# Segment sum of a two-layer graph network: two of the three bf16 parts of a message read as views of fp32 words

## The chip, the cores and the metric

The kernel runs on one core of a Trainium2 chip. The metric is the device time of one execution in microseconds. The kernel before takes 888.09 us, the median of three runs (888.04, 888.09 and 889.54).

## The reference

Two message-passing layers over the same 625 nodes and 20,625 edges (sorted by destination), with 256 features, in fp32. Each layer is added to its input and layer-normalised.

```python
# layer 0, edge_feat 256 wide
e = relu(edge_feat @ We1 + be1) @ We2 + be2          # 256 -> 512 -> 256
msg = relu(node_feat[src] + e)
out_h = segment_sum(msg, dst, num_segments=625)
out = relu(((1 + eps[0]) * node_feat + out_h) @ Wn1 + bn1) @ Wn2 + bn2

# layer 1, edge_attr 64 wide
ei = concatenate([x[src], edge_attr], axis=-1)
core = maximum(ei @ W1 + b1, 0) @ W2 + b2
gate = sigmoid(ei @ Wg + bg)
agg = segment_sum(gate * core, dst, num_segments=625)
out = layernorm(agg + x) * gamma + beta
```

## The kernel before, in words

Both layers walk the edges in 41 blocks of 512 (four tiles of 128 edges; the last block has two tiles). A block index `b` is processed by all engines in a software pipeline that each engine's program writes out by hand: `step(b)` (inside `run_steps`, with a loop of two steps per turn in the middle) works on blocks b, b-1 and b-2. Everything is double-buffered by the block's parity `q`; semaphores order the engines, and each engine's own order of work is the order of the lines of its `step`.

fp32 accuracy is kept by splitting operands. For the dense products an operand is split in a high and a low part (`hi` on ScalarE L390, `lo` on GpSimd L322, `hl_chunk` and `rl` on VectorE L873 and L1015), and TensorE makes three products for each. Layer 0 does the first product at L567 (`h_mm`) and the second at L583 (`z_mm`); layer 1 transposes the gathered rows (L701), adds the edge part (L707), makes the gate's product (L722) and the second product (L736, `c_tile`).

The message of a block, `mf` (128 edges by 4 tiles by 256 features, fp32), is formed by VectorE: `m0` (L880) adds the product and the gathered rows in layer 0, `m1` (L1024) multiplies the product and the gate in layer 1. Each works on a pair of tiles, 128x512. Then the message is split into three bf16 parts `mp[0]`, `mp[1]` and `mp[2]`, since the segment sum is a TensorE product of these parts with a 0/1 matrix of bf16 (`one_hot`, L838):

1. `part0` (ScalarE, L425) writes `mp[0]`, the message rounded to bf16, in layer 0 with the relu.
2. `rest` (VectorE, L889 in layer 0, L891 in layer 1) replaces `mf` by the message less `mp[0]`.
3. `part1` (ScalarE, L432) writes `mp[1]`, that remainder rounded to bf16.
4. `part2` (VectorE, L900) writes `mp[2]`, what is then left. In layer 1 the last tile of a block is done by GpSimd instead, in `part2_last` (L351).

`scatter` (TensorE, L551) multiplies: for two halves of the features, four tiles and three parts, 24 products in a block, each with a part's 128x128 as the stationary operand and 64 columns of the one-hot matrix as the moving one. `add_window` (VectorE, L859) adds the 64-node window to `acc`. The last blocks have keep-warm products (L602) between the second product and the scatter.

GpSimd gathers the rows of the source nodes by indirect DMA (L306, four in a block, after a small instruction `turn`, L304) and prepares the next indices (L294). In layer 1 its step is: the gather for block b+1, `part2_last` of block b-2, `lo` of block b+1. SyncE loads the edge features (L231, L239, L240).

The semaphores around the change: `mp0_done` (from L425), `rest_done` (L889, L891), `mp1_done` (L432), `mp2_done` (L900), `mp2_pool` (L351), `summed` (the last scatter product of a block). `part0` waits for `summed` of two blocks before, since `mp` is read by the scatter; `m1` waits for `mp2_pool`, since `mf` is read by part2_last:

```python
act.wait_ge(L[k]["summed"], b - 1)        # part0, ScalarE
dve.wait_ge(L[1]["mp2_pool"], b - 1)      # m1, VectorE
pe.wait_ge(S["mp2_done"], 2 * b + pairs_of(b))    # scatter, TensorE
```

Of the kernel before, what the change touches and what calls it, by code (L numbers as in the profile page):

```python
# [25 lines left out]
BF16 = mybir.dt.bfloat16  # L26
# [69 lines left out]
def gnn_two_layers(nc, x, xT, src, dst, dst_first, efT, eaT, We1, be1, We2, be2, Wn1, bn1, Wn2, bn2, eps,  # L96
                   W1, b1, W2, b2, Wg, bg, gamma, beta, out):
    with ExitStack() as ctx:
# [6 lines left out]
        def two(name):  # L105
# [75 lines left out]
        mp = [sb(f"mp_{n}", [P, 2, TPB, D], BF16) for n in range(3)]  # L181
# [16 lines left out]
              ("hi_done", "lo_done", "h_mm", "h_evac", "hl_done", "z_mm", "window_mm", "m_done", "mp0_done", "rest_done", "mp1_done", "mp2_done",  # L198
# [90 lines left out]
        def _(pool):  # L289
# [57 lines left out]
            def part2_last(b, q):  # L347

                pool.wait_ge(L[1]["mp1_done"], 2 * b + pairs_of(b))
                t = tiles_of(b) - 1  # L350
                nc.gpsimd.tensor_tensor(mp[2][:, q, t, :], mf[:, q, t, :], mp[1][:, q, t, :],  # L351
                                        ALU.subtract).then_inc(L[1]["mp2_pool"], 1)
# [26 lines left out]
        def _(act):  # L379
# [37 lines left out]
            def part0(k, b, q, c):  # L417

                tiles = slice(2 * c, 2 * c + 2)
                act.wait_ge(L[k]["m_done"], 2 * b + c + 1)  # L420
                if at_least(b, 2):
                    act.wait_ge(L[k]["summed"], b - 1)
                elif k == 1:
                    act.wait_ge(L[0]["summed"], NBLK)
                nc.scalar.activation(mp[0][:, q, tiles, :], mf[:, q, tiles, :],  # L425
                                     ACT.Relu if k == 0 else ACT.Copy).then_inc(L[k]["mp0_done"], 1)

            def part1(k, b, q, c):

                tiles = slice(2 * c, 2 * c + 2)  # L430
                act.wait_ge(L[k]["rest_done"], 2 * b + c + 1)
                nc.scalar.activation(mp[1][:, q, tiles, :], mf[:, q, tiles, :], ACT.Copy).then_inc(L[k]["mp1_done"], 1)  # L432

            def step0(b, half, q):
                second = inside(b - 2) and pairs_of(b - 2) == 2
                if second:
                    part0(0, b - 2, q, 1)
                if inside(b):
                    h_chunk(b, q, 0)
                if second:  # L440
                    part1(0, b - 2, q, 1)
                if inside(b):
                    for m in range(1, KH):
                        h_chunk(b, q, m)
                if inside(b - 1):
                    part0(0, b - 1, 1 - q, 0)
                if not isinstance(b, int) or b + 2 < NBLK:
                    hi(0, b + 2, half + 1, q, KD)
                if inside(b - 1):
                    part1(0, b - 1, 1 - q, 0)  # L450
# [53 lines left out]
            def step1(b, half, q):  # L504
                if inside(b):
                    rh(b, q, 0)
                if inside(b - 2) and pairs_of(b - 2) == 2:
                    part1(1, b - 2, q, 1)
# [6 lines left out]
                if inside(b - 1):  # L515
                    part0(1, b - 1, 1 - q, 0)
# [624 lines left out]
```

## Time and profile before

| | |
|---|---|
| median of three runs | 888.09 us (888.04 to 889.54) |
| the profiled execution | span 891.5 us; its own time is not shown apart from the span |
| TensorE busy | 837.0 us, 94% |
| VectorE busy | 644.1 us, 72% |
| ScalarE busy | 543.0 us, 61% |
| GpSimd busy | 578.7 us, 65% |
| mean granted TensorE clock | 0.979 of full speed |
| layer 0's blocks | about 19 to 511 us |
| layer 1's blocks | about 557 to 869 us |

PE is TensorE's products, PEld its loads of stationary operands (they overlap the products), DVE is VectorE, ACT ScalarE, POOL GpSimd. Times of a row are in microseconds from the start of the span, unless it says ns. A bracket at the end of a row is the idle time of the engine ahead of it and what ended it; "issue" is time in which the engine waited for nothing that the profile shows. L numbers are lines of the kernel before.

### The profile page before, as it was taken

How to read it: one execution, taken by the hardware profiler on the slowest of the kernel's cores; microseconds unless marked ns; L12 is line 12 of the kernel's file. 1: busy time of each engine (PE TensorE's matmuls, PEld its weight loads, DVE VectorE, ACT ScalarE, POOL GpSimd, SP SyncE). 2: the span in 40 equal slices, each digit the busy share in tenths (PEclk: the TensorE clock that was granted, in tenths of full speed). 3: DMA queues.
4: the chain of work that ended last, by engine and by line, in shares of the span. 5: the costliest groups of instructions: out<-in, count | busy, mean ns of one | idle time of the engine just before them, and what ended most of it. 6: DMA issues, size and time to landing. Idle time of an engine off the chain costs nothing.

```text
span 891.5 us, 20870 instructions
## 1 busy us (share of the span) xinstructions
PE 837.0 (94%) x7118; PEld 766.8 (86%) x7118; DVE 644.1 (72%) x1082; ACT 543.0 (61%) x894; POOL 578.7 (65%) x625
## 2 busy tenths in 40 slices
PE   6999999999999999999999989799999999999991
PEld 5899999999999999999999977688989999898980
DVE  5577776776666677666676643498888888888884
ACT  4477766666666666666667421466666666666661
POOL 3666666676666676666676103788888888888820
PEclk9999999999999999999999999799999999999997
DMA  5933333333223333223322003656656666666601
GB/s 154 268 109 95 95 94 94 94 88 88 74 79 94 94 89 87 75 79 94 94 81 67 20 3 96 186 158 175 186 167 183 185 184 177 173 176 172 178 26 31
DMA packets 45706, 103.93 MB, mean 117 GB/s; under 512 B 7981, under 2 KB 13593, under 8 KB 45674
## 3 DMA queue, kind: packets, MB, share of 16 engines
q0 software_dynamic: 20864, 63.89, 25.2%
q1 hardware_dynamic: 24378, 39.62, 15.0%
q8 instruction: 18, 0.29, 0.1%
q14 instruction: 14, 0.11, 0.0%
q10 hardware_dynamic: 432, 0.00, 0.0%
HBM read 100.93 MB, written 2.56 MB: 116 GB/s over the span
## 4 chain that ended last, share of the span: by engine, by line
PE 61%; POOL 17%; issue 10%; DMA 6%; DVE 3%; ACT 1%; POOLq 0%; SPq 0%; ACTq 0%; DVEq 0%
PE bank L583 26%; PE bank L567 25%; POOL xg L306 11%; DMA xg<-ptab,src_slot 5%; PE bank L551 4%; POOL xl L322 3%; POOL mp L351 1%; DMA be2b<-in_be 1%; PE bank L602 1%; PE bank L736 1%; PE bank L639 1%; PE bank L668 1%; POOL turn L304 1%; DMA ptab<-mf_gate 1%; POOL src_slot L294 1%
## 5 line engine op out<-in xcount | busy, mean ns | idle before, releaser
L322 POOL TENSOR_TENSOR xl<-raw,xh 128x1024 fp32r<-128x1024 f32 (+2 forms) x81 | 146.7, 1811 | 129.7 <-ACT xh L390 129.6
L425 ACT ACTIVATE mp<-mf_gate 128x512 bf16<-128x512 f32 x162 | 102.1, 631 | 198.4 <-DVE mf_gate L880 115.8
L306 POOL DMA_INDIRECT xg<-xtab,src_slot x162 | 184.3, 1138 | 43.4 <-issue 43.2
L306 POOL DMA_INDIRECT xg<-ptab,src_slot x162 | 163.3, 1008 | 44.1 <-issue 44.1
L583 PE MATMUL bank<-we_l,hh 128*128 128x256 f32 x648 | 183.4, 283 | 0.0
L583 PE MATMUL bank<-we_h,hh 128*128 128x256 f32 x648 | 183.2, 283 | 0.0
L583 PE MATMUL bank<-we_h,hl 128*128 128x256 f32 x648 | 183.2, 283 | 0.0
L873 DVE TENSOR_TENSOR hl<-hf,hh 128x512 fp32r<-128x512 f32 (+1 forms) x164 | 115.2, 703 | 73.2 <-ACT hf L415 73.2
L900 DVE TENSOR_TENSOR mp<-mf_gate,mp 128x512 bf16<-128x512 f32 (+1 forms) x162 | 151.6, 936 | 4.2 <-ACT mp L432 3.1
L567 PE MATMUL bank<-xh,we_h 128*128 128x512 f32 (+1 forms) x328 | 132.3, 403 | 8.0 <-issue 5.4
L412 ACT ACTIVATE hh<-bank,be1c 128x512 fp32r<-128x512 f32 (+1 forms) x164 | 112.4, 685 | 31.4 <-PE bank L567 31.4
L567 PE MATMUL bank<-xh,we_l 128*128 128x512 f32 (+1 forms) x328 | 128.2, 391 | 0.0
L567 PE MATMUL bank<-xl,we_h 128*128 128x512 f32 (+1 forms) x328 | 127.7, 389 | 0.0
L583 PEld LDWEIGHTS bank<-we_h,hh 128*128 128x128 f32 x648 | 124.2, 192 | 1.5
L583 PEld LDWEIGHTS bank<-we_l,hh 128*128 128x128 f32 x648 | 124.2, 192 | 1.5
L583 PEld LDWEIGHTS bank<-we_h,hl 128*128 128x128 f32 x648 | 124.2, 192 | 0.0
L432 ACT ACTIVATE mp<-mf_gate 128x512 bf16<-128x512 f32 x162 | 101.2, 625 | 29.9 <-DVE mf_gate L889 15.9
L415 ACT ACTIVATE hf<-bank,be1c 128x512 f32<-128x512 f32 (+1 forms) x164 | 112.4, 685 | 5.5 <-DVE hl L873 5.5
L736 PE MATMUL bank<-w_h,hh 128*128 128x256 f32 x324 | 91.8, 283 | 0.0
L736 PE MATMUL bank<-w_l,hh 128*128 128x256 f32 x324 | 91.6, 283 | 0.0
L736 PE MATMUL bank<-w_h,hl 128*128 128x256 f32 x324 | 91.6, 283 | 0.0
L880 DVE TENSOR_TENSOR mf_gate<-bank,xg 128x512 f32<-128x512 f32 x81 | 55.9, 690 | 42.7 <-PE bank L583 42.2
(120 smaller groups left out, 1664.6 us busy)
## 6 DMA issues: line engine op xcount, KB each, us to landing
raw<-in_efT SPq DMA_DIRECT2D x40, 512.0 KB, 4.0
raw<-in_eaT SPq DMA_DIRECT2D x80, 128.0 KB, 2.9
xg<-xtab,src_slot POOLq DMA_INDIRECT x162, 3.0
xg<-ptab,src_slot POOLq DMA_INDIRECT x162
ptab<-mf_gate SPq DMA_DIRECT2D x5, 250.0 KB
wn<-in_Wn SPq DMA_DIRECT2D x2, 512.0 KB
xn<-in_x SPq DMA_DIRECT2D x1, 625.0 KB
xtab<-yn SPq DMA_DIRECT2D x1, 625.0 KB
```

What stands on the lines that cost most here:

```text
L306: nc.gpsimd.indirect_dma_start(xg[:, q, t, 0:width], None, table, bass.IndirectOffsetOnAxis(ap=src_slot[:, q, t:t + 1].bitcast(U32), axis= ...
L322: nc.gpsimd.tensor_tensor(xl[:, q, 0:n, 0:e], raw[:, q, 0:n, 0:e], xh[:, q, 0:n, 0:e].bitcast(F32), ALU.subtract).then_inc(L[k]["lo_done"], 1)
L412: nc.scalar.activation(hh[:, q, m, 0:e], bank[m][:, 0:e], ACT.Relu, bias=be1c[:, m:m + 1])
L415: nc.scalar.activation(hf[:, m % 2, 0:e], bank[m][:, 0:e], ACT.Relu, bias=be1c[:, m:m + 1]).then_inc(L[0]["h_evac"], 1)
L425: nc.scalar.activation(mp[0][:, q, tiles, :], mf[:, q, tiles, :], ACT.Relu if k == 0 else ACT.Copy).then_inc(L[k]["mp0_done"], 1)
L432: nc.scalar.activation(mp[1][:, q, tiles, :], mf[:, q, tiles, :], ACT.Copy).then_inc(L[k]["mp1_done"], 1)
L567: mm = nc.tensor.matmul(bank[m][:, 0:e], we1[w][:, k, m * P:(m + 1) * P], v[:, q, k, 0:e], start=(n == 0), stop=(n == len(passes) - 1))
L583: mm = nc.tensor.matmul(bank[4 + c][:, (t % 2) * D:(t % 2 + 1) * D], v[:, q, k, t * P:(t + 1) * P], we2[w][:, k, :], start=(n == 0), stop= ...
L736: mm = nc.tensor.matmul(bank[4 + c][:, (t % 2) * D:(t % 2 + 1) * D], lhs, rhs, start=(n == 0), stop=(n == len(passes) - 1))
L873: nc.vector.tensor_tensor(hl[:, q, m, 0:e], hf[:, m % 2, 0:e], hh[:, q, m, 0:e].bitcast(F32), ALU.subtract).then_inc(L[0]["hl_done"], 1)
L880: nc.vector.tensor_tensor(mf[:, q, 2 * c:2 * c + 2, :], bank[4 + c][:, :].rearrange("p (t d) -> p t d", t=2), xg[:, q, 2 * c:2 * c + 2, 0: ...
L900: nc.vector.tensor_tensor(mp[2][:, q, tiles, :], mf[:, q, tiles, :], mp[1][:, q, tiles, :], ALU.subtract).then_inc(L[k]["mp2_done"], 1)
```

## The change

`mp[0]` and `mp[1]` are no longer written. A bf16 number is the upper half of an fp32 word, so `upper(words)` takes an fp32 tile as bf16 and keeps every second element: the message cut off (not rounded) to bf16. The remainder gets a tile of its own, `rf` (fp32), so `mf` stays as it is; the third part is `low` (bf16), the only one that is written. Line numbers in the diff are those of the kernel before.

```diff
@@ -178,7 +178,12 @@
-        mp = [sb(f"mp_{n}", [P, 2, TPB, D], BF16) for n in range(3)]
+        rf = sb("rf", [P, 2, TPB, D])
+        low = sb("low", [P, 2, TPB, D], BF16)
+
+        def upper(words):
+
+            return words.bitcast(BF16)[..., 1::2]
@@ -346,9 +351,13 @@
             def part2_last(b, q):
 
-                pool.wait_ge(L[1]["mp1_done"], 2 * b + pairs_of(b))
+                pool.wait_ge(L[1]["rest_done"], 2 * b + pairs_of(b))
+                if at_least(b, 2):
+                    pool.wait_ge(L[1]["summed"], b - 1)
+                else:
+                    pool.wait_ge(L[0]["summed"], NBLK)
                 t = tiles_of(b) - 1
-                nc.gpsimd.tensor_tensor(mp[2][:, q, t, :], mf[:, q, t, :], mp[1][:, q, t, :],
+                nc.gpsimd.tensor_tensor(low[:, q, t, :], rf[:, q, t, :], upper(rf[:, q, t, :]),
                                         ALU.subtract).then_inc(L[1]["mp2_pool"], 1)
@@ -414,40 +423,23 @@
-            def part0(k, b, q, c):
+            def relu(b, q, c):
 
                 tiles = slice(2 * c, 2 * c + 2)
-                act.wait_ge(L[k]["m_done"], 2 * b + c + 1)
-                if at_least(b, 2):
-                    act.wait_ge(L[k]["summed"], b - 1)
-                elif k == 1:
-                    act.wait_ge(L[0]["summed"], NBLK)
-                nc.scalar.activation(mp[0][:, q, tiles, :], mf[:, q, tiles, :],
-                                     ACT.Relu if k == 0 else ACT.Copy).then_inc(L[k]["mp0_done"], 1)
-
-            def part1(k, b, q, c):
-
-                tiles = slice(2 * c, 2 * c + 2)
-                act.wait_ge(L[k]["rest_done"], 2 * b + c + 1)
-                nc.scalar.activation(mp[1][:, q, tiles, :], mf[:, q, tiles, :], ACT.Copy).then_inc(L[k]["mp1_done"], 1)
+                act.wait_ge(L[0]["m_done"], 2 * b + c + 1)
+                nc.scalar.activation(mf[:, q, tiles, :], mf[:, q, tiles, :], ACT.Relu).then_inc(L[0]["relu_done"], 1)
 
             def step0(b, half, q):
                 second = inside(b - 2) and pairs_of(b - 2) == 2
                 if second:
-                    part0(0, b - 2, q, 1)
+                    relu(b - 2, q, 1)
                 if inside(b):
-                    h_chunk(b, q, 0)
-                if second:
-                    part1(0, b - 2, q, 1)
-                if inside(b):
-                    for m in range(1, KH):
+                    for m in range(KH):
                         h_chunk(b, q, m)
                 if inside(b - 1):
-                    part0(0, b - 1, 1 - q, 0)
+                    relu(b - 1, 1 - q, 0)
                 if not isinstance(b, int) or b + 2 < NBLK:
                     hi(0, b + 2, half + 1, q, KD)
-                if inside(b - 1):
-                    part1(0, b - 1, 1 - q, 0)
@@ -504,19 +496,12 @@
             def step1(b, half, q):
                 if inside(b):
                     rh(b, q, 0)
-                if inside(b - 2) and pairs_of(b - 2) == 2:
-                    part1(1, b - 2, q, 1)
                 if inside(b):
                     rh(b, q, 1)
                 if not isinstance(b, int) or b + 1 < NBLK:
                     hi(1, b + 1, half + (q == 1), 1 - q, 1)
                 if inside(b - 1):
                     gates(b - 1, 1 - q)
-                if inside(b - 1):
-                    part0(1, b - 1, 1 - q, 0)
-                    if pairs_of(b - 1) == 2:
-                        part0(1, b - 1, 1 - q, 1)
-                    part1(1, b - 1, 1 - q, 0)
@@ -540,17 +525,19 @@
...
                     for f in range(KD):
                         for t in range(tiles_of(b)):
-                            for part, m in enumerate(mp):
-                                mm = nc.tensor.matmul(bank[6 + u][:, f * WIN:(f + 1) * WIN], m[:, q, t, f * P:(f + 1) * P],
-                                                      onehot[:, u, t, :], start=(t == 0 and part == 0),
-                                                      stop=(t == tiles_of(b) - 1 and part == len(mp) - 1))
+                            cols = slice(f * P, (f + 1) * P)
+                            parts = (upper(mf[:, q, t, cols]), upper(rf[:, q, t, cols]), low[:, q, t, cols])
+                            for n, part in enumerate(parts):
+                                mm = nc.tensor.matmul(bank[6 + u][:, f * WIN:(f + 1) * WIN], part,
+                                                      onehot[:, u, t, :], start=(t == 0 and n == 0),
+                                                      stop=(t == tiles_of(b) - 1 and n == len(parts) - 1))
@@ -877,27 +864,25 @@
                 dve.wait_ge(L[0]["z_mm"], 2 * b + c + 1)
                 if c == 0:
                     dve.wait_ge(gathered[0][q], all_gathered(b, half))
+                    if at_least(b, 2):
+                        dve.wait_ge(L[0]["summed"], b - 1)
...
             def rest(k, b, q, c):
 
                 tiles = slice(2 * c, 2 * c + 2)
-                dve.wait_ge(L[k]["mp0_done"], 2 * b + c + 1)
+                dve.wait_ge(L[0]["relu_done"] if k == 0 else L[1]["m_done"], 2 * b + c + 1)
                 m = mf[:, q, tiles, :]
-                if k == 0:
-                    ins = nc.vector.scalar_tensor_tensor(out=m, in0=m, scalar=0.0, in1=mp[0][:, q, tiles, :], op0=ALU.max, op1=ALU.subtract)
-                else:
-                    ins = nc.vector.tensor_tensor(m, m, mp[0][:, q, tiles, :], ALU.subtract)
-                ins.then_inc(L[k]["rest_done"], 1)
+                nc.vector.tensor_tensor(rf[:, q, tiles, :], m, upper(m), ALU.subtract).then_inc(L[k]["rest_done"], 1)
 
             def part2(k, b, q, c):
 
                 tiles = slice(2 * c, 2 * c + 2)
-                dve.wait_ge(L[k]["mp1_done"], 2 * b + c + 1)
+                dve.wait_ge(L[k]["rest_done"], 2 * b + c + 1)
                 if k == 1 and c == pairs_of(b) - 1:
                     tiles = slice(2 * c, 2 * c + 1)
-                nc.vector.tensor_tensor(mp[2][:, q, tiles, :], mf[:, q, tiles, :], mp[1][:, q, tiles, :],
+                nc.vector.tensor_tensor(low[:, q, tiles, :], rf[:, q, tiles, :], upper(rf[:, q, tiles, :]),
                                         ALU.subtract).then_inc(L[k]["mp2_done"], 1)
@@ -1019,8 +1004,10 @@
 
                 dve.wait_ge(L[1]["z_mm"], 2 * b + c + 1)
                 dve.wait_ge(L[1]["gate_done"], b + 1)
-                if at_least(b, 2):
-                    dve.wait_ge(L[1]["mp2_pool"], b - 1)
+                if c == 0 and at_least(b, 2):
+                    dve.wait_ge(L[1]["summed"], b - 1)
+                elif c == 0:
+                    dve.wait_ge(L[0]["summed"], NBLK)
```

## Rows read from the trace of the kernel before

**Rows 1.** The page: busy times, and the chain that ended last.

```profile
PE 837.0 (94%) x7118; PEld 766.8 (86%) x7118; DVE 644.1 (72%) x1082; ACT 543.0 (61%) x894; POOL 578.7 (65%) x625
PE 61%; POOL 17%; issue 10%; DMA 6%; DVE 3%; ACT 1%; POOLq 0%; SPq 0%; ACTq 0%; DVEq 0%
```

**Rows 2.** Windows: stretch, length, busy of PE, PEld, DVE, ACT, POOL; clock, DMA.

```profile
100.00:500.00 400.00, 399.55 (x3189) 365.33 (x3188) 278.93 (x404) 265.52 (x435) 259.75 (x234) 1.00 0.29 85
600.00:850.00 250.00, 238.38 (x2441) 225.41 (x2440) 217.50 (x407) 164.71 (x270) 212.84 (x273) 1.00 0.63 177
```

**Rows 3.** The chain of waits, 300 to 330 us: start, length, what.

```profile
301.68 5.55 PE bank L567 x24
307.23 5.75 PE bank L583 x48
312.98 0.72 PE bank L551 x24
```

**Rows 4.** TensorE's waits, 600 to 850 us: total, times, longest.

```profile
PE bank L701 <- DMA xg<-ptab,src_slot: 10.5, 20, 1.2
```

**Rows 5.** Timeline of GpSimd, one block of layer 1: start, length.

```profile
706.83 0.18 POOL L304 TENSOR_TENSOR turn<-iota 1x1 f32<-1x1 f32 x1
...
712.07 0.68 POOL L351 TENSOR_TENSOR mp<-mf_gate,mp 128x256 bf16<-128x256 f32 x1
712.70 1.29 POOL L322 TENSOR_TENSOR xl<-raw,xh 128x512 fp32r<-128x512 f32 x1
```

**Rows 6.** Groups by line, 600 to 850 us; the last of the whole run.

```profile
L306 POOL DMA_INDIRECT xg<-ptab,src_slot x136 | 136.9, 1006 | 37.3 <-issue 37.3
...
L322 POOL TENSOR_TENSOR xl<-raw,xh 128x1024 fp32r<-128x1024 f32 x39 | 93.3, 2392 | 114.8 <-ACT xh L390 114.8
```

**Rows 7.** Groups by line and shape, whole run, ScalarE and VectorE.

```profile
L425 ACT ACTIVATE mp<-mf_gate 128x512 bf16<-128x512 f32 x162 | 102.1, 631 | 198.4 <-DVE mf_gate L880 115.8 <-DVE mf_gate L1024 82.5
L432 ACT ACTIVATE mp<-mf_gate 128x512 bf16<-128x512 f32 x162 | 101.2, 625 | 29.9 <-DVE mf_gate L889 15.9 <-DVE mf_gate L891 14.0
...
L891 DVE TENSOR_TENSOR mf_gate<-mf_gate,mp 128x512 f32<-128x512 f32 x81 | 55.2, 684 | 0.5 <-ACT mp L425 0.5
```

**Rows 8.** Timeline, the drain of layer 0.

```profile
508.38 2.76 PEld L602 LDWEIGHTS bank<-ones_f 128*128 128x128 f32 x24
...
511.35 0.41 PEld L551 LDWEIGHTS bank<-onehot,mp 128*128 128x128 bf16 x12 [0.20 <-DVE mp L900]
```

**Rows 9.** Timeline, the drain of layer 1.

```profile
861.33 0.68 DVE L891 TENSOR_TENSOR mf_gate<-mf_gate,mp 128x512 f32<-128x512 f32 x1
861.93 1.20 DVE L900 TENSOR_TENSOR mp<-mf_gate,mp 128x512 bf16<-128x512 f32 x2
...
862.76 0.91 POOL L351 TENSOR_TENSOR mp<-mf_gate,mp 128x256 bf16<-128x256 f32 x1 [4.95 <-ACT mp L432]
...
863.74 0.77 PEld L551 LDWEIGHTS bank<-onehot,mp 128*128 128x128 bf16 x24 [2.05 <-DVE mp L900]
...
864.43 4.39 PEld L602 LDWEIGHTS bank<-ones_f 128*128 128x128 f32 x24
```

**Rows 10.** Timeline of the scatter's loads, layer 0, and the load after them.

```profile
300.80 0.76 PEld L551 LDWEIGHTS bank<-onehot,mp 128*128 128x128 bf16 x24
301.49 0.19 PEld L567 LDWEIGHTS bank<-xh,we_h 128*128 128x128 f32 x1
```

**Rows 11.** Timeline of four transposes, layer 1, and the product after them.

```profile
701.35 0.60 PE L701 MATMUL bank<-ident,xg 128*128 128x128 f32 x4
701.71 0.48 PE L707 MATMUL bank<-xh,wp 128*128 128x512 f32 x1
```

**Rows 12.** An idle of TensorE near 33 us; windows with the granted clock (fifth column).

```profile
35.22 0.47 PE L567 MATMUL bank<-xh,we_h 128*128 128x512 f32 x1 [1.83 <-issue]
...
36.00:40.00 4.00, 4.00 (x19) 1.00 0.97 250
...
864.50:867.50 3.00, 3.00 (x19) 0.50 0.00 0
```

More of the change, by code:

```diff
@@ L197, in gnn_two_layers @@
         L = [{n: sem(f"{n}_l{k}") for n in
-              ("hi_done", "lo_done", "h_mm", "h_evac", "hl_done", "z_mm", "window_mm", "m_done", "mp0_done", "rest_done", "mp1_done", "mp2_done",
+              ("hi_done", "lo_done", "h_mm", "h_evac", "hl_done", "z_mm", "window_mm", "m_done", "relu_done", "rest_done", "mp2_done",
                "slot_done", "oh_done", "acc_done", "u_mm", "rh_done", "rl_done",
@@ L542, in scatter @@
                 for w in range(NWIN if gen else 1):
-                    n = NWIN * b + w if gen else b
+                    at = NWIN * b + w if gen else b
                     u = w % 2 if gen else q
-                    pe.wait_ge(S["oh_done"], n + 1)
+                    pe.wait_ge(S["oh_done"], at + 1)
                     if at_least(b, 2) or w >= 2 or (gen and at_least(b, 1)):
-                        pe.wait_ge(S["acc_done"], n - 1)
+                        pe.wait_ge(S["acc_done"], at - 1)
                     for f in range(KD):
                         for t in range(tiles_of(b)):
-                            for part, m in enumerate(mp):
-                                mm = nc.tensor.matmul(bank[6 + u][:, f * WIN:(f + 1) * WIN], m[:, q, t, f * P:(f + 1) * P],
-                                                      onehot[:, u, t, :], start=(t == 0 and part == 0),
-                                                      stop=(t == tiles_of(b) - 1 and part == len(mp) - 1))
+                            cols = slice(f * P, (f + 1) * P)
[4 more added lines that the diff above has]
+                                                      stop=(t == tiles_of(b) - 1 and n == len(parts) - 1))
                     mm.then_inc(S["summed" if w == (NWIN - 1 if gen else 0) else "window_mm"], 1)
```

## The prediction

> **What bounds the kernel now.** I read the busy shares and the chain of waits on the page first, then the stretches of the two layers, then single blocks. TensorE is busy for 94% of the span, and the chain names it for 61% and GpSimd for 17% [rows 1]. The reader should see two regimes. In layer 0 (100 to 500 us) TensorE is busy 399.55 of 400 us while ScalarE is busy 265.52 and VectorE 278.93 [rows 2]. A block there is 5.55 us of L567, 5.75 of L583 and 0.72 of the scatter L551, 12.02 us, one straight after another [rows 3]. Nothing on ScalarE or VectorE ends a wait of TensorE there.
>
> In layer 1 (600 to 850 us) TensorE is idle for 250 - 238.38 = 11.6 us, and the one wait of size is L701's for gathered rows, 10.5 us [rows 2, 4]. These gathers come from GpSimd, which runs with no hole: from one turn (706.83) to the end of the next lo (712.70 + 1.29) there is nothing but its own instructions and their issue [rows 5]. A clean cycle takes 7.15 us; 136 gathers in 250 us, four in a block, make 34 blocks and 7.35 us on average, since the gathers take 1006 ns on average instead of the clean 950 or so, and 37.3 us go to their issue [rows 6]. So GpSimd sets the pace of layer 1, and TensorE has 11.6/34 = 0.34 us of slack in a block. VectorE is idle for (250 - 217.50)/34 = 0.96 us in one [rows 2].
>
> **Part by part.** The times are of one execution with a span of 891.5 us; its own time isn't shown apart from that. It is 3.4 us above the median of the three runs, so I put the changes on the median, 888.09. A measurement here tells about 0.2%, that is 1.8 us, from no change.
>
> (1) ScalarE loses L432 in both layers (162 x 625 ns = 101 us) and L425 in layer 1 (81 x 631 ns = 51 us); in layer 0 L425 becomes a relu in place, of the same tile, which I cost at the same 631 ns [rows 7]. In the steady stretches this 152 us is worth nothing: ScalarE is busy 66% of both, and no wait of TensorE or GpSimd there ends at it [rows 2, 4, 5]. In layer 1 the cover is GpSimd's cycle: were it shorter, VectorE with 6.4 us of work in a block would be next, and TensorE with 7.0.
>
> (2) VectorE keeps as many instructions. L889 becomes a subtraction of two operands like L891, 684 ns [rows 7]; whatever it took before, it lies in layer 0 under TensorE's cover, where VectorE is busy 70%. The second operand of rest and part2 is now a bf16 view at a step of 4 bytes. No row has such an operand. The lower bound is the 684 ns, the upper bound a doubling. rest twice and the two L900 are 2 x 0.68 + 1.20 = 2.6 us in a block of layer 1 [rows 9], so a doubling less the 0.96 of slack would be +1.6 us x 41 = +66 us. The nearest row is L891, which walks fp32 words at that same step of 4 bytes at full rate, so I take nothing.
>
> (3) GpSimd's part2_last (L351, 0.68 us [rows 5]) is on the path of layer 1. Its second operand becomes strided too. With two dense fp32 operands lo takes 2392 ns for 1024 columns and 1.29 us for 512 [rows 5, 6], which goes on to about 0.73 us for 256. If the strided view costs as much as dense fp32 it is +0.05 x 41 = +2 us; below, nothing. I take nothing, since two of the three operands stay as they are, and keep +2 for the range.
>
> (4) The waits moved: m0, m1 and part2_last now wait for the sums of two blocks earlier. TensorE issues the scatter of that block before the product that m0 or m1 waits for anyway, so nothing queued behind them on VectorE waits longer. part2_last waits for rest instead of ScalarE's copy: earlier, but in steady state it starts where GpSimd's gathers end, not where its wait ends [rows 5]. No transfer is added or moved past another.
>
> (5) The drain of layer 0. The last scatter starts at 511.35 behind ScalarE's copy and part2. The copy goes, but TensorE had stood idle only 0.20 us before it: the keep-warm products fill the rest [rows 8]. Worth -0.2 us.
>
> (6) The drain of layer 1. For block 39 rest ends at 862.01, then comes the copy L432 (0.63), part2_last runs from 862.76 to 863.67, and the scatter's loads start at 863.74 after 2.05 us of idle [rows 9]. Without the copy part2_last is ready 0.7 us earlier. But there the two L900 of VectorE run (861.93 to 863.13, 0.68 and half as wide 0.42 when undisturbed), and part2_last, 0.68 us elsewhere, took 0.91 beside them and ended 0.54 after them [rows 5, 9]: they take turns. In turns, 0.68 + 0.42 + 0.54 us from 861.93 ends at 863.57, or at about 863.4 if GpSimd goes between the two. If they don't, the gain is 0.7 + 0.2. I take -0.3 us (between 0 and -0.9), since these rows show turns. Behind the scatter stand keep-warm products, 4.39 us, which last longer than the next block's chain, so nothing more is gained at the end.
>
> (7) The scatter's weight loads. 16 of its 24 loads in a block read 128 columns at a step of two bf16 elements. Now 24 pairs are issued in 301.49 - 300.80 = 0.69 us, 29 ns each [rows 10]. No row has a strided load. The lower bound is no cost, since the 64 moving columns cover it: 256 columns more cost 231 - 120 = 111 ns (5.55 us/24 against 5.75/48 [rows 3]), so 64 columns are 28 of the 29 ns. The upper bound is the load of fp32 words at the same step of 4 bytes: four transposes in 701.71 - 701.35 = 0.36 us, 90 ns each with 128 moving columns [rows 11]. I take no cost: the load is hidden now and may grow somewhat before it shows.
>
> Sum: -0.2 - 0.3 = -0.5 us, 887.6.
>
> A rule speaks against step (7). The Trainium skill (TensorE: Matmul & The Clock Gate, Weight-path perf modes) says that a fast load reads 32 bits at a time, two bf16, with no win for fp32; a step of two elements would throw half of that away and load like fp32. The same section also allows packed or strided columns, and by that line nothing is lost. No trace here has yet decided between them.
>
> **Rivals.** *A, the strided loads show.* At the pace of the fp32 loads less 64 moving columns, 90 - 28 = 62 ns, a load costs 33 ns more, x 16 = 0.53 us in a block. In layer 0 there is no slack: x 41 = 22 us. In layer 1, 0.34 us of it is covered: 0.19 x 41 = 8 us. Together 887.6 + 30 = 917. At the full 90 ns it would be 61 x 16 = 0.98 us, +40 and +26, 954. For it: 4 bytes a column is what those slower loads walk, and layer 0 has no cover at all. Against: the load would have to outgrow 28 ns of cover. It decides from the point where the pair takes more than 29 ns; 3 ns more on 16 loads already cost 2 us in layer 0. This is the side on which the kernel is slower. *B, the clock holds at the end.* After the 2 us of idle the keep-warm products ran at the lower level (granted 0.50, 1.2 GHz): 24 in 4.39 us against 2.8 elsewhere, while an idle of 1.83 us near 33 us left it at 1.00 (2.4 GHz) [rows 8, 9, 12]. My idle of about 1.7 may fall on either side. If it holds, -1.6 more: 886.0. *C, layer 1 gets a cleaner cycle.* The work of VectorE shifts against that of GpSimd, and part of the 0.2 us in a block by which 7.35 exceeds 7.15 goes: up to -8, half of it 883.5. For: the stretched gathers; against: VectorE's order and durations stay. *D, strided operands are slow on VectorE or GpSimd:* anything up to step (2)'s +66; a quarter more on rest and part2 would be covered. That the change doesn't do what it says is excluded: the copies are gone from the code.
>
> **Numbers.** My forecast 0.40 (0.34 within 0.2%, 0.03 either side), A 0.26, B 0.17 (0.12 beyond 0.2%, 0.05 within), C 0.13, D 0.04. Faster 0.03 + 0.12 + 0.13 = 0.28; same 0.34 + 0.05 = 0.39; slower 0.03 + 0.26 + 0.04 = 0.33. The forecast's own range is 885.3 (step (6)'s 0.9, and B) to 889.7 (step (3)'s 2). A goes above that, and I take it in to its first price: 885 to 917. Left out are A at the full 90 ns, most of D and the better half of C.
>
> **What would show it.** Right: 24 pairs of the scatter still in 0.69 us and their loads at their present length (24 in 0.76 us) [rows 10]; a block of layer 0 still 12.0 us or little more; GpSimd's cycle 7.15 us with part2_last at 0.68; ScalarE's busy time down by about 150 us. Wrong: longer loads and a scatter of 1 us or more (A); keep-warm products at 115 ns each at the end (B); gathers nearer 950 ns (C); rest or part2 over 0.69 us (D).

## The result, and the profile after

The changed kernel takes 884.23 us, the median of 11 runs (882.44 to 887.92), against 891.19 us for the kernel before in 11 runs beside them (888.04 to 893.48). The ratio is 0.9921, with a 95% interval of 0.9902 to 0.994: 7.0 us faster, where 0.5 us was forecast and 885.0 was the lower end of the range. The median of before is 3.1 us above the 888.09 of the three runs shown earlier, on which the forecast and its range were put: the time lies 0.8 us below the range, but the change itself is 7.0 us where the range had room for 3.1. The profiled executions differ by 891.5 - 883.2 = 8.3 us.

The page of the changed kernel, busy times and chain [against rows 1]:

```profile
PE 835.4 (95%) x7118; PEld 765.4 (87%) x7118; DVE 636.3 (72%) x1082; ACT 422.0 (48%) x651; POOL 575.9 (65%) x625
...
PE 61%; POOL 17%; issue 9%; DMA 8%; DVE 2%; POOLq 1%; SPq 0%; ACT 0%; ACTq 0%; DVEq 0%
```

ScalarE lost 243 instructions and 121 us of busy time (the relu in place stayed). The prediction had about 150: added up one by one, the instructions that went are 102.1 + 101.2 - 51.2 = 152 us, but where instructions overlap, the busy time counts the stretch once. The shares of the chain are nearly the same, and GpSimd lost 2.8 us. The windows of the two layers, with the columns of [rows 2]:

```profile
100.00:500.00 400.00, 399.55 (x3190) 365.33 (x3189) 274.45 (x400) 239.31 (x366) 257.12 (x232) 1.00 0.28 84
600.00:850.00 250.00, 242.62 (x2494) 229.55 (x2493) 219.77 (x414) 91.27 (x139) 207.95 (x271) 1.00 0.60 176
```

Layer 0 is unchanged to the hundredth: TensorE was and is busy 399.55 of 400 us. In layer 1 TensorE is now idle for 7.4 us instead of 11.6 and gets through 2494 products instead of 2441. So most of the time came out of layer 1. The chain in layer 0 [against rows 3]:

```profile
301.54 5.55 PE bank L554 x24
307.08 5.75 PE bank L570 x48
312.83 0.72 PE bank L538 x24
```

The strided weight loads of the scatter, all 1944 of the run (count, then min/median/max in ns, then first and last start):

```profile
L538 PEld LDWEIGHTS bank<-onehot,mf_gate x648: 96/98/100, 46.4 to 860.9; 128*128 128x128 bf16 x162
...
L538 PEld LDWEIGHTS bank<-onehot,rf x648: 98/98/100, 46.4 to 860.9; 128*128 128x128 bf16 x162
...
L538 PEld LDWEIGHTS bank<-onehot,low x648: 98/98/98, 46.4 to 860.9; 128*128 128x128 bf16 x162
```

The two strided parts (mf_gate, rf) load in 98 ns like the packed one (low), and 24 pairs still follow each other within 0.69 us. The timeline of the scatter's loads and of the load behind them [against rows 10]:

```profile
300.66 0.10 PEld L538 LDWEIGHTS bank<-onehot,mf_gate 128*128 128x128 bf16 x1
...
301.35 0.19 PEld L554 LDWEIGHTS bank<-xh,we_h 128*128 128x128 f32 x1
```

The groups by line and shape, whole run [against rows 7]:

```profile
L311 POOL DMA_INDIRECT xg<-ptab,src_slot x162 | 161.4, 996 | 44.2 <-issue 42.8 <-DVE rf L877 1.2
...
L877 DVE TENSOR_TENSOR rf<-mf_gate 128x512 f32<-128x512 f32 x162 | 110.9, 686 | 28.6 <-ACT mf_gate L430 28.6
...
L430 ACT ACTIVATE mf_gate<-mf_gate 128x512 f32<-128x512 f32 x81 | 51.2, 632 | 146.6 <-DVE mf_gate L869 146.6
```

VectorE's subtract with the strided view takes 686 ns, where the one with a packed copy took 684; the relu 632, where 631 was assumed. What did change is on GpSimd. One block of its timeline [against rows 5]:

```profile
629.55 0.18 POOL L309 TENSOR_TENSOR turn<-iota 1x1 f32<-1x1 f32 x1
629.89 0.99 POOL L311 DMA_INDIRECT xg<-ptab,src_slot  x1 [0.15 <-issue]
631.18 0.95 POOL L311 DMA_INDIRECT xg<-ptab,src_slot  x1 [0.30 <-issue]
632.43 1.07 POOL L311 DMA_INDIRECT xg<-ptab,src_slot  x1 [0.30 <-issue]
633.81 0.94 POOL L311 DMA_INDIRECT xg<-ptab,src_slot  x1 [0.30 <-issue]
634.75 0.20 POOL L299 COPY src_slot<-src_all 128x4 int32 x1
634.90 0.62 POOL L360 TENSOR_TENSOR low<-rf 128x256 bf16<-128x256 f32 x1
635.47 1.30 POOL L327 TENSOR_TENSOR xl<-raw,xh 128x512 fp32r<-128x512 f32 x1
```

In this block GpSimd still runs with no hole, but part2_last (L360) takes 0.62 us here, not 0.68. The rest of the difference is in when its turns (L309; L304 before) start. From their starts in both timelines the 8.3 us divide as follows:

| stretch, us | before | after | difference |
|---|---|---|---|
| start to the first turn of layer 1 | 552.07 | 551.40 | -0.67 |
| first to sixth turn | 35.95 | 35.32 | -0.63 |
| sixth to last turn, 35 blocks | 258.97 | 253.81 | -5.16 |
| last turn to the end | 44.51 | 42.67 | -1.84 |

Of the 35 blocks, the shortest took 7.11 us before and 7.04 after, a saving of about 0.065 us in each or 2.3 us in all. The other 2.9 us are mostly the long blocks: 13 of the 35 took over 7.4 us before, 6 after. One block of 8.1 to 8.4 us, the 24th of the 35, stands in every profile of this document: GpSimd stands idle for over 1 us there ahead of one of its gathers, so that block is no part of the difference. (It is 8.26 us long before and 8.34 after.) A long block of before, the timeline of VectorE:

```profile
663.15 0.43 DVE L838 TENSOR_TENSOR onehot<-iota,dst_r 128x256 bf16<-128x256 f32 x1
663.50 0.68 DVE L891 TENSOR_TENSOR mf_gate<-mf_gate,mp 128x512 f32<-128x512 f32 x1
664.11 0.28 DVE L859 TENSOR_TENSOR acc<-acc,bank 128x128 f32 x1
664.30 0.68 DVE L891 TENSOR_TENSOR mf_gate<-mf_gate,mp 128x512 f32<-128x512 f32 x1
664.90 0.68 DVE L900 TENSOR_TENSOR mp<-mf_gate,mp 128x512 bf16<-128x512 f32 x1
```

and that of GpSimd over the same time:

```profile
663.26 0.37 POOL L304 TENSOR_TENSOR turn<-iota 1x1 f32<-1x1 f32 x1
663.78 1.27 POOL L306 DMA_INDIRECT xg<-ptab,src_slot  x1 [0.15 <-issue]
665.35 1.05 POOL L306 DMA_INDIRECT xg<-ptab,src_slot  x1 [0.30 <-issue]
666.71 0.95 POOL L306 DMA_INDIRECT xg<-ptab,src_slot  x1 [0.30 <-issue]
```

The turn takes 0.37 instead of 0.18 us beside the one-hot (L838), and the first gather 1.27 instead of 0.99: it lies under two rest instructions (L891) and ends 0.07 us after the second. In the block of the changed kernel shown above, the turn fell ahead of the one-hot and kept its 0.18.

This pattern makes 7 of the 13 long blocks of before and 1 of the 6 of the changed kernel. In 5 and 4 of them the turn is short and the second gather is long instead, as here in the changed kernel:

```profile
681.36 1.44 POOL L311 DMA_INDIRECT xg<-ptab,src_slot  x1 [0.30 <-issue]
```

Gathers that no VectorE instruction with two operands in SBUF (one-hot, rest, part2) overlaps are never long: the 34 of them between 600 and 840 us of the changed kernel took at most 0.96 us.

### The profile page after: what moved, and what is told of

It is laid out like the page before. It is cut to its first block, busy times and chain, and to the rows that moved or that the text cites. A ratio compares the mean times of both kernels' runs of the same rounds, so it can differ in the third digit from the quotient of the medians.

```text
span 883.2 us, 20495 instructions
## 1 busy us (share of the span) xinstructions
PE 835.4 (95%) x7118; PEld 765.4 (87%) x7118; DVE 636.3 (72%) x1082; ACT 422.0 (48%) x651; POOL 575.9 (65%) x625
## 4 chain that ended last, share of the span: by engine, by line
PE 61%; POOL 17%; issue 9%; DMA 8%; DVE 2%; POOLq 1%; SPq 0%; ACT 0%; ACTq 0%; DVEq 0%
PE bank L570 26%; PE bank L554 25%; POOL xg L311 12%; DMA xg<-ptab,src_slot 6%; PE bank L538 4%; POOL xl L327 3%; DMA be2b<-in_be 1%; PE bank L589 1%; POOL low L360 1%; PE bank L626 1%; PE bank L655 1%; PE bank L723 1%; DMA ptab<-mf_gate 1%; POOL src_slot L299 1%; POOL turn L309 0%
## 5 line engine op out<-in xcount | busy, mean ns | idle before, releaser
L311 POOL DMA_INDIRECT xg<-xtab,src_slot x162 | 181.8, 1123 | 43.3 <-issue 43.2
L311 POOL DMA_INDIRECT xg<-ptab,src_slot x162 | 161.4, 996 | 44.2 <-issue 42.8
L885 DVE TENSOR_TENSOR low<-rf 128x512 bf16<-128x512 f32 (+1 forms) x162 | 150.1, 927 | 0.1
L494 ACT ACTIVATE hh<-bank 128x512 fp32r<-128x512 f32 (+1 forms) x82 | 48.7, 594 | 200.1 <-PE bank L694 200.1
L877 DVE TENSOR_TENSOR rf<-mf_gate 128x512 f32<-128x512 f32 x162 | 110.9, 686 | 28.6 <-ACT mf_gate L430 28.6
L430 ACT ACTIVATE mf_gate<-mf_gate 128x512 f32<-128x512 f32 x81 | 51.2, 632 | 146.6 <-DVE mf_gate L869 146.6
```

The lines of the kernel that those rows point to most:

```text
L311: nc.gpsimd.indirect_dma_start(xg[:, q, t, 0:width], None, table, bass.IndirectOffsetOnAxis(ap=src_slot[:, q, t:t + 1].bitcast(U32), axis= ...
L430: nc.scalar.activation(mf[:, q, tiles, :], mf[:, q, tiles, :], ACT.Relu).then_inc(L[0]["relu_done"], 1)
L877: nc.vector.tensor_tensor(rf[:, q, tiles, :], m, upper(m), ALU.subtract).then_inc(L[k]["rest_done"], 1)
L885: nc.vector.tensor_tensor(low[:, q, tiles, :], rf[:, q, tiles, :], upper(rf[:, q, tiles, :]), ALU.subtract).then_inc(L[k]["mp2_done"], 1)
```

## The experiments

Two theories were set against each other at first. One (theory G in the expectations): the gain comes from part2_last alone, through its second operand. The other (rival S): it comes from the chain, that is from ScalarE's copies and the waits on them, which moves VectorE's work against GpSimd's. "35 blocks" below is always sixth to last turn of the profiled execution.

**e1_pool_view: the kernel before, with only part2_last's second operand changed.**

```
-  nc.gpsimd.tensor_tensor(mp[2][:, q, t, :], mf[:, q, t, :], mp[1][:, q, t, :],
+  nc.gpsimd.tensor_tensor(mp[2][:, q, t, :], mf[:, q, t, :], mf[:, q, t, :].bitcast(BF16)[..., 1::2],
```

> The kernel before with one operand changed: GpSimd's part2_last subtracts the upper-half view of mf instead of the copy mp[1]. For one tile in four of layer 1 the third part is therefore another number (the copy's part is not taken off again). Theory G (GpSimd sets layer 1's pace and the view makes its subtraction cheaper): part2_last falls from 0.68 to 0.61 us, the clean cycle from 7.12 to 7.06 us, and the kernel gains 41 x 0.065 = 2.7 us, ratio 0.997, more if the shorter cycle also meets VectorE's subtractions at better moments (up to 0.992). Rival S (ScalarE's copies were what cost time): part2_last stays at 0.68 or its shortening is worth nothing, ratio 1.000.

Measured: 888.66 us against 892.74, ratio 0.9957 (0.9934 to 0.9981). 35 blocks took 254.12 us, as in the changed kernel, with 6 blocks over 7.4 us. So this one operand brings the whole gain of the steady blocks, with ScalarE's copies and all waits as before. In the time it brings 3.8 us of the 7.0 (1.7 to 5.9). At the end of layer 1, part2_last being shorter, TensorE's idle is 1.94 us, where it was 2.05, and the 24 keep-warm products behind it take 2.76 us instead of 4.39, the timeline of the weight loads:

```profile
858.36 0.77 PEld L551 LDWEIGHTS bank<-onehot,mp 128*128 128x128 bf16 x24 [1.94 <-DVE mp L900]
859.06 2.76 PEld L602 LDWEIGHTS bank<-ones_f 128*128 128x128 f32 x24
```

**e2_pool_dense: the changed kernel, with part2_last's second operand a packed bf16 tile.**

```
+  dense = sb("dense", [P, D], BF16)
...
-  nc.gpsimd.tensor_tensor(low[:, q, t, :], rf[:, q, t, :], upper(rf[:, q, t, :]),
+  nc.gpsimd.tensor_tensor(low[:, q, t, :], rf[:, q, t, :], dense[:, :],
```

> The kernel after with one operand changed: part2_last subtracts a dense bf16 tile of zeros instead of the view. For one tile in four of layer 1 the second part is therefore not taken off the third. Theory G: part2_last goes back to 0.68 us, and 2.7 us or more of the 7 are lost: ratio to the kernel before 0.995 to 1.000. Rival S: nothing is lost, ratio 0.992.

Measured: 888.65 us, ratio 0.9964 (0.994 to 0.9988). part2_last is back at 677 ns; 35 blocks took 256.33 us, 10 of them over 7.4. It lost 3.8 of the 7.0 us and kept 3.2. The expectation allowed for that (0.995 to 1.000), but theory G by itself does not say where the 3.2 come from.

**e4_chain_views: the changed kernel, with ScalarE's two copies of layer 1 back, and rest, part2 and part2_last waiting for them as before.** All readers use the views.

```
+                if inside(b - 2) and pairs_of(b - 2) == 2:
+                    part1(1, b - 2, q, 1)
...
+                    part0(1, b - 1, 1 - q, 0)
+                    if pairs_of(b - 1) == 2:
+                        part0(1, b - 1, 1 - q, 1)
+                    part1(1, b - 1, 1 - q, 0)
...
-  dve.wait_ge(L[0]["relu_done"] if k == 0 else L[1]["m_done"], 2 * b + c + 1)
+  dve.wait_ge(L[0]["relu_done"] if k == 0 else L[1]["mp0_done"], 2 * b + c + 1)
...
-  dve.wait_ge(L[k]["rest_done"], 2 * b + c + 1)
+  dve.wait_ge(L[0]["rest_done"] if k == 0 else L[1]["mp1_done"], 2 * b + c + 1)
...
-  pool.wait_ge(L[1]["rest_done"], 2 * b + pairs_of(b))
+  pool.wait_ge(L[1]["mp1_done"], 2 * b + pairs_of(b))
```

> The kernel after, with layer 1's two copies on ScalarE put back in the places and with the waits that they had before (rest waits for the first, part2 and part2_last for the second), while TensorE, VectorE and GpSimd still read the views. Theory G: the steady part keeps its gain, only the start (1.1 us) and the drain (1.8 us) of layer 1 go back: ratio about 0.995. Rival S: the whole gain goes, ratio 0.999 to 1.000.

Measured: 886.64 us, ratio 0.993 (0.9907 to 0.9953), 35 blocks 253.84. The gain stays although the copies and their waits are there: the theory of the chain falls. Whether the start and the end of layer 1 lose something by them, as was expected (0.995), this interval does not tell.

**e5_copies_unwaited: the same copies, for which nobody waits.**

```
+                if inside(b - 2) and pairs_of(b - 2) == 2:
+                    part1(1, b - 2, q, 1)
...
+                    part0(1, b - 1, 1 - q, 0)
+                    if pairs_of(b - 1) == 2:
+                        part0(1, b - 1, 1 - q, 1)
+                    part1(1, b - 1, 1 - q, 0)
```

> As the run before, but nobody waits for the two copies: ScalarE has the work of before and its queue the old order, the chain of the message is the new one. If the start and the drain gain from the shorter chain, ratio 0.992 as in the kernel after; if they gain because ScalarE's other work (rh, hi, gates) no longer stands behind the copies, ratio about 0.995.

Measured: 885.59 us, ratio 0.9928 (0.9905 to 0.9952), 35 blocks 253.96. ScalarE's work in layer 1 costs nothing.

**f1_before_again: the kernel before, unchanged, as a null test.**

> The kernel before, run again for a second profile and as a measure of what no change looks like: ratio 1.000 within 0.25%. In the profile, from the sixth turn of GpSimd in layer 1 to the last (35 blocks) the first profile of before has 259.0 us. If that is typical, this one has 258 to 260; if the phase between VectorE and GpSimd is chance, it may lie anywhere from 249 (35 x 7.12) up to 262.

Measured: 892.79 us against 891.16, ratio 1.003 (1.0011 to 1.005). The interval leaves out 1, and nothing was changed. So differences of 0.3% here, 2.7 us, say nothing, whatever their interval; the prediction had put that bound at 0.2%. 35 blocks took 258.31 us, 12 over 7.4 us, where the first profile of the same kernel had 258.97 and 13. They repeat better than the rest: the first turn of layer 1 comes at 550.96 us (552.07 in the first profile), and from the last turn to the end it is 45.6 us (44.51). So the 0.67 us before layer 1 in the table above are within what repeats differently without a change. The lengths inside layer 1 repeat better than the times do, and e1's 0.43% and e2's 0.36%, just above this bound, need them.

**f2_layer0_only: the change in layer 0, the old copies, waits and operands in layer 1.**

```
-  parts = (upper(mf[:, q, t, cols]), upper(rf[:, q, t, cols]), low[:, q, t, cols])
+  parts = (upper(mf[:, q, t, cols]), upper(rf[:, q, t, cols]), low[:, q, t, cols]) if k == 0 else (mp[0][:, q, t, cols], mp[1][:, q, t, cols], low[:, q, t, cols])
```

> Layer 0 as in the kernel after, layer 1 as before: TensorE reads the two copies there, mf is overwritten, GpSimd subtracts the dense copy. If the part of the gain that is not GpSimd's (about 3 us of 7) comes from the end of layer 0, ratio 0.997 to 0.999; if it all lies in layer 1, 1.000. 35 blocks of layer 1 as in before, about 259 us.

Measured: 891.38 us, ratio 0.9996 (0.9973 to 1.002), 35 blocks 259.13. Layer 0 brings nothing.

**f3_all_on_vector: the changed kernel without part2_last; VectorE writes the whole third part.**

```
-  if k == 1 and c == pairs_of(b) - 1:
-      tiles = slice(2 * c, 2 * c + 1)
...
-  part2_last(b - 2, q)
...
-  pe.wait_ge(S["mp2_pool"], b + 1)
```

> The kernel after, with the third part of the last tile of a block in layer 1 made by VectorE in its second part2 (512 columns instead of 256); GpSimd has no subtraction of its own there but lo. Theory G: GpSimd's cycle falls by 0.61 to about 6.45 us and no longer sets the pace; TensorE with about 7.0 us of work does, VectorE rises to 6.7. 35 blocks in about 246 us instead of 253.8: ratio to before about 0.983. Rival S, or a bound elsewhere (VectorE): no gain over the kernel after, 0.992 or worse.

Measured: 880.91 us (880.65 to 880.96), ratio 0.9882 (0.986 to 0.9904), the best version that computes the same. 35 blocks took 249.66 us, 7.13 each: 4.1 us less than in the changed kernel, though not the 246 expected. The windows view of it, columns as in [rows 2]:

```profile
600.00:840.00 240.00, 234.71 (x2429) 223.45 (x2428) 223.61 (x404) 90.08 (x136) 195.17 (x235) 1.00 0.65 182
```

VectorE has taken over the work and is busy 93% of the time, and still the block is shorter: GpSimd, at 195.17 of 240, now waits for others at its turn, which it did not in this stretch before, and TensorE is busy 98%:

```profile
L309 POOL TENSOR_TENSOR turn<-iota 1x1 f32<-1x1 f32 x33 | 6.0, 183 | 2.9 <-DVE mf_gate L985 2.9
```

The mean gather takes even longer, 1054 ns, but now there is some slack behind it.

**f4_psum_operand: the changed kernel, with the first operand of layer 1's rest and part2 on VectorE read from PSUM.**

```
+  first = m if k == 0 else spare(q)
-  nc.vector.tensor_tensor(rf[:, q, tiles, :], m, upper(m), ALU.subtract).then_inc(L[k]["rest_done"], 1)
+  nc.vector.tensor_tensor(rf[:, q, tiles, :], first, upper(m), ALU.subtract).then_inc(L[k]["rest_done"], 1)
...
+  first = rf[:, q, tiles, :] if k == 0 else spare(q, tiles.stop - tiles.start)
-  nc.vector.tensor_tensor(low[:, q, tiles, :], rf[:, q, tiles, :], upper(rf[:, q, tiles, :]),
+  nc.vector.tensor_tensor(low[:, q, tiles, :], first, upper(rf[:, q, tiles, :]),
```

> The kernel after, with rest and part2 of layer 1 taking their first operand from a spare stretch of zeros in PSUM instead of SBUF, so that only one operand is in SBUF. The second and third parts of layer 1's messages are therefore not the message's. If VectorE instructions with two SBUF operands are what stretches GpSimd's gathers, all gathers take 0.95 to 1.0 us and 35 blocks take 35 x 7.06 = 247 us instead of 253.8: ratio about 0.985. If the stretched gathers have another cause, they stay, 0.992.

Measured: 879.59 us, ratio 0.9875 (0.9851 to 0.9898), 35 blocks 248.99, one of them over 7.4 us (the one that all profiles have, 8.26 us, which the expected 247 us left out) and all others but two 7.05 to 7.11. This kernel is a test only: with zeros as the operand it leaves the message out of layer 1's second and third parts. The groups of GpSimd and VectorE, 600 to 840 us:

```profile
L884 DVE TENSOR_TENSOR rf<-bank,mf_gate 128x512 f32<-128x512 f32 x68 | 46.4, 683 | 0.0
...
L311 POOL DMA_INDIRECT xg<-ptab,src_slot x134 | 129.0, 962 | 36.9 <-issue 34.1 <-DVE rf L884 2.4 <-DMA xg<-ptab,src_slot 0.3
```

VectorE's instruction is as long as before, 683 ns, and only reads one operand less from SBUF; the mean gather falls from 998 to 962 ns. One block has the same meeting as the long block of before, to 0.01 us: the rest instructions start 0.24 and 1.04 us behind the turn and the first gather 0.52. Its timelines of VectorE and GpSimd:

```profile
755.97 0.68 DVE L884 TENSOR_TENSOR rf<-bank,mf_gate 128x512 f32<-128x512 f32 x1
...
756.77 0.68 DVE L884 TENSOR_TENSOR rf<-bank,mf_gate 128x512 f32<-128x512 f32 x1
```

```profile
755.73 0.37 POOL L309 TENSOR_TENSOR turn<-iota 1x1 f32<-1x1 f32 x1
756.25 0.99 POOL L311 DMA_INDIRECT xg<-ptab,src_slot  x1 [0.15 <-issue]
```

The turn still takes 0.37 us beside the one-hot, which still has both operands in SBUF, but the gather takes 0.99 instead of 1.27, and the block 7.27 us. It is the operand and not the moment of the meeting that decides: what stretches GpSimd's gathers is a VectorE instruction with both operands in SBUF. The Trainium skill (SBUF — State Buffer, Who interferes with whom) says that such an instruction contends with a GpSimd instruction that reads SBUF; the turn beside the one-hot, 0.37 us for 0.18, agrees, and these rows show the same for the gathers that GpSimd issues.

**g1_fp32_operand, g2_view_of_other, g3_short_dense: what part2_last's duration hangs on, and what its duration does to the block.** g1 and g2 change the second operand in the changed kernel, g3 narrows the instruction in the kernel before.

```
 g1:  -  upper(rf[:, q, t, :])      +  mf[:, q, t, :]
 g2:  -  upper(rf[:, q, t, :])      +  upper(mf[:, q, t, :])
 g3:  -  mp[2][:, q, t, :], mf[:, q, t, :], mp[1][:, q, t, :]
      +  mp[2][:, q, t, 0:228], mf[:, q, t, 0:228], mp[1][:, q, t, 0:228]
```

> The kernel after with part2_last's second operand the dense fp32 words of mf instead of the view of rf; for one tile in four of layer 1 the third part is another number. Known: 0.68 us with a dense bf16 operand, 0.61 with the view. If the view is cheap because its elements lie 4 bytes apart like those of the other operand, the fp32 operand takes 0.61 too; if dense fp32 costs more (as forecast from lo, 0.73), it takes 0.70 to 0.75.

> As the run before, with the upper-half view of mf, another tile than the first operand's. If the view is cheap because both operands are the same words, it takes 0.68; if because of the step of 4 bytes, 0.61.

> The kernel before with part2_last on 228 of 256 columns: the third part of the last 28 columns of one tile in four of layer 1 is left as it was. All operands dense as before. From lo, (2392 - 1290)/512 = 2.15 ns a column, it takes 0.68 - 0.06 = 0.62 us. If only the length of GpSimd's cycle matters, this does what the view did: 35 blocks of layer 1 in about 254 us instead of 259 and fewer blocks over 7.4 us (6, not 13), ratio 0.995 to 0.997. If the view itself does something else (the way it holds the read port against VectorE), it gains no more than 35 x 0.06 = 2 us there, 257 us.

part2_last in the view of one tile, min/median/max in ns; first in the kernel before:

```profile
L351 POOL TENSOR_TENSOR mp<-mf_gate,mp x41: 668/677/909, 577.6 to 866.1; 128x256 bf16<-128x256 f32 x41
```

in the changed kernel:

```profile
L360 POOL TENSOR_TENSOR low<-rf x41: 602/614/993, 577.6 to 858.6; 128x256 bf16<-128x256 f32 x41
```

in e1_pool_view:

```profile
L351 POOL TENSOR_TENSOR mp<-mf_gate x41: 609/614/852, 577.3 to 860.8; 128x256 bf16<-128x256 f32 x41
```

in e2_pool_dense:

```profile
L363 POOL TENSOR_TENSOR low<-rf,dense x41: 670/677/1053, 577.6 to 861.0; 128x256 bf16<-128x256 f32 x41
```

in g1_fp32_operand:

```profile
L360 POOL TENSOR_TENSOR low<-rf,mf_gate x41: 726/741/1121, 578.5 to 878.2; 128x256 bf16<-128x256 f32 x41
```

in g2_view_of_other:

```profile
L360 POOL TENSOR_TENSOR low<-rf,mf_gate x41: 726/742/1122, 577.0 to 878.9; 128x256 bf16<-128x256 f32 x41
```

in g3_short_dense:

```profile
L351 POOL TENSOR_TENSOR mp<-mf_gate,mp x41: 621/627/864, 578.0 to 862.7; 128x228 bf16<-128x228 f32 x41
```

The fp32 operand is always there, and the second one varies: packed bf16 677 ns, packed fp32 of another tile 741, a strided bf16 view of another tile 742, the strided view of the very words of the first operand 614. So the view is not quick because of its step or its type: of another tile it costs as much as whole fp32 words, where either reading in g2's expectation had 0.68 or 0.61 us. It is quick when both operands are the same words. No run tells whether they must be the very same words or only lie in the same tile.

The effect on the time goes far beyond the duration. g1 took 904.71 us and g2 905.66 (one run each, the kernel before 893.34), g3 889.08, ratio 0.9952 (0.9931 to 0.9974). The profiles in order of part2_last's duration, one of each kernel:

| part2_last, us | kernels | 35 blocks, us | blocks over 7.4 us |
|---|---|---|---|
| 0.614 | changed, e1, e4, e5 | 253.8 to 254.1 | 6, 6, 6, 5 |
| 0.627 | g3 | 256.0 | 11 |
| 0.677 | before, f1, f2, e2 | 259.0, 258.3, 259.1, 256.3 | 13, 12, 15, 10 |
| 0.741 | g1, g2 | 270.3, 274.3 | 30, 33 |
| none | f3 | 249.7 | 3 |

From 0.677 to 0.741 the blocks should lengthen by 0.064 x 35 = 2.2 us, and they lengthen by 11 to 15. The table is not a clean line: e2 has part2_last at 0.677 us and yet 2.0 us less than f1, and g3, only 0.013 us longer in part2_last than e1, has blocks that are 1.9 us longer, nearer to the 257 that its expectation had for a view that does more than shorten the instruction than to the 254 for one that does not. In the time g3 and e1 are alike (0.9952 and 0.9957). So the blocks grow with this instruction by far more than it does itself, but that its length alone does it is not shown: g1 and g2 change the operand together with the length, and g3, which changes the length alone, brings 2.3 to 2.9 us of the 4.2 to 4.9 that e1 brings. In g2 nearly every block (31 of the 35) has the pattern of the long one shown above; its timeline of GpSimd:

```profile
657.44 0.36 POOL L309 TENSOR_TENSOR turn<-iota 1x1 f32<-1x1 f32 x1
657.96 1.27 POOL L311 DMA_INDIRECT xg<-ptab,src_slot  x1 [0.15 <-issue]
659.53 1.05 POOL L311 DMA_INDIRECT xg<-ptab,src_slot  x1 [0.31 <-DVE rf L877]
```

The turn at 0.36 and the first gather at 1.27 us are those of the long block of before, to 0.01 us.

## Why the prediction missed

**What bounds the kernel** was right: TensorE in layer 0 without slack, GpSimd in layer 1, and ScalarE in neither (e4, e5, f2).

**Step (3) failed.** It took nothing for part2_last (L351, GpSimd's subtraction on the path of layer 1), allowed +0.05 us as the upper end and wrote "below, nothing". The runs showed -0.063 us (677 to 614 ns). The step reasoned that two of three operands stay as they are. But the change turned two operands in two tiles into one tile read twice, and no row of before had such an operand on GpSimd. For an instruction on the pacing engine that no row shows, a gain should have been kept as the lower bound, since nothing excluded one. Its upper bound was right in kind: g1 and g2 cost 0.064 us more. (Its own line through lo's durations gives 1.29 - 256 x 0.00215 = 0.74 us, which g1 then took, and not the 0.73 that it wrote.)

**Its price per block was off too.** The step multiplied a duration by the 41 blocks; 0.063 x 41 would have been 2.6 us. The steady blocks alone gave 5.2 in the profile. That is rival C, with a chance of 0.13: "VectorE's order and durations stay" was the argument against it. Both stay indeed, but GpSimd's own cycle had changed, and with it how often a gather meets a rest instruction. The mechanism of C is shown (f4: fewer operands from SBUF, gathers at 962 ns, no long blocks but the one that all have), and so is that the blocks grow by much more than part2_last does where it gets longer (g1, g2). Where it gets shorter, e1 has 4.9 us less in 35 blocks for 2.2 us of its own, but g3 has 2.9 us less than the first profile of before for 1.8, and there the growth is not told apart from something that the view does besides. How the length of a cycle sets where the two engines meet is only argued: GpSimd's clean cycle, 7.04 to 7.11 us, lies close above the 7.0 us of TensorE, which VectorE follows, so a small difference may decide whether a meeting passes or stays.

**Steps (1), (2), (4) and (7)** were right at nothing. The copies are free (e5), the strided VectorE operand costs 686 ns for 684, and the weight loads 98 ns. Of the moved waits of step (4) no run takes one away; VectorE's idle before m1 stayed 29.1 us in the 250 of layer 1, put to TensorE's product in both profiles. Rival A, which had 0.26, fell with the loads. Of the two lines of the Trainium skill (TensorE: Matmul & The Clock Gate, Weight-path perf modes) that step (7) weighed, the one that allows strided columns agrees with these rows; a loss from reading 32 bits at a time does not show. Rival D fell for VectorE; on GpSimd it would have been true of a view of another tile.

**Steps (5) and (6)** were right in size. The idle before the last scatter of layer 0 is gone, 0.20 us. The drain of layer 1 in the changed kernel, the timeline of VectorE, GpSimd and the weight loads:

```profile
855.08 0.69 DVE L877 TENSOR_TENSOR rf<-mf_gate 128x512 f32<-128x512 f32 x1
...
855.69 1.44 DVE L885 TENSOR_TENSOR low<-rf 128x512 bf16<-128x512 f32 x2
855.85 0.99 POOL L360 TENSOR_TENSOR low<-rf 128x256 bf16<-128x256 f32 x1 [4.51 <-DVE rf L877]
...
857.17 0.10 PEld L538 LDWEIGHTS bank<-onehot,mf_gate 128*128 128x128 bf16 x1 [1.61 <-DVE low L885]
...
857.86 2.76 PEld L589 LDWEIGHTS bank<-ones_f 128*128 128x128 f32 x24
```

From the end of rest to the scatter's first load it is 857.17 - 855.77 = 1.40 us, where it was 863.74 - 862.01 = 1.73 [rows 9]: 0.33 less, with VectorE and GpSimd taking turns as the step had it (1.44 us for the two parts that took 1.20, 0.99 for the 0.61). The keep-warm products behind it took 2.76 us instead of 4.39, as rival B had it: the granted clock in this stretch was 1.00 (2.4 GHz), after an idle of 1.61 us, and 0.50 (1.2 GHz) before, after 2.05 [rows 9, 12] (in rows 12 the clock is the fourth column, not the fifth). B's 1.6 us is in this profile. It goes with a shorter idle and not with the whole change: e1, with the old chain and an idle of 1.94 us, kept the full clock as well, and so did the eight other profiles with 1.18 to 1.96 us, while f1 and f2, with 2.05 and 2.06, had the lower level again (24 keep-warm products in 4.39 and 4.05 us). No run varied this idle alone.

**The sum and the range.** Three things came together that the prediction had priced one at a time: step (3), which its range gave nothing on the lower side, C, which it left out of the range by half, and B. In the profile of the changed kernel they are 2.3, 2.9 and 1.6 us of the 8.3. C's price, 883.5, lies 0.7 us from the measured time, but that is chance: it was 4.6 us below a base that came out 3.1 us higher. The lower end of the forecast's own range, by its terms 888.09 - 0.2 - 0.9 - 1.6 = 885.4, was written as 885.3.

**What stays open.** e1 and e2 split the 7.0 us into 3.8 for part2_last and 3.2 for all else. The split is not clean, since B's 1.6 us is in both profiles: e2 keeps it after an idle of 1.66 us.

```profile
860.30 2.76 PEld L592 LDWEIGHTS bank<-ones_f 128*128 128x128 f32 x24
```

Besides it, e2's profile shows 2.0 us less in the steady blocks than f1 and 2.6 less than the first profile of before; neither layer 0 (f2) nor the copies (e4, e5) bring that, and the null test moved by 0.3% on its own. It is not told apart from the spread of the runs.

## What to carry to other kernels

Where an edit changes the operands of an instruction on the pacing engine, even only from a copy to a view, keep a gain and a loss in the range unless a row has that very operand pattern. Where two engines run at nearly the same cycle and disturb each other, a change of 0.06 us in one of them is not worth that times the number of blocks: look at the spread of the block lengths first, and count the long ones. And here more than shortening the instruction on the pacing engine came from taking it off: GpSimd's share given to VectorE, which was then 93% busy, made 880.91 us and 4.1 us less in the 35 blocks.

## What the chip showed that was not expected

- GpSimd's subtract of 256 columns takes 614 ns if its second operand lies in the words of the first, 677 with a packed bf16 tile, 741 and 742 with another fp32 tile, whole or read as upper halves.
- Gathers issued by GpSimd take 0.95 us undisturbed (the first of a block 0.99) and up to 1.44, in the changed kernel, where VectorE instructions with two SBUF operands lie over them; with one of the two in PSUM the mean is 962 ns instead of 998.
- A bf16 weight load at a step of two elements takes 98 ns like a packed one, and load and product pairs follow each other every 29 ns as before.
- An unchanged kernel differed from itself by a ratio of 1.003 (1.0011 to 1.005).
